# Second attention on chip: transposed projections in f32r parts, 32 rows per head, maximum units of the first own rows behind the last feed-forward tile

## The edit

q and k of the second attention are projected directly in transposed form (weights as the stationary operand, normalised rows as the moving one). The weight columns of a head stand twice side by side, so that a head owns 32 rows: 16 with the high f32r part and 16 with the low one of k (K_FULL), against Q_HIGH (high part of q in both halves) and Q_LOW. K_ONES has the high part of k in the first 16 rows of a head and ones in the others; Q_MAX has the low part of q and the negated maximum. Each product of scores is one pair of f32r products on 32 rows. Scores need no device memory. The down product of the last four tiles of the first feed-forward is interleaved with the first transposes, keys, queries and values (BESIDE_DOWN); all maximum units of the first own tile come after its last tile; PSUM banks are handed out by one plan. The weights of q and k are loaded twice in pieces of 16 columns during the first attention. Exponentials and value products go in pairs of key tiles.

```diff
-EARLY_MB = range(sum(1 for o, _, _ in UNITS_MB if o == 0))
-LATE_MB = range(len(EARLY_MB), len(UNITS_MB))
-AHEAD = 2
-RUNS_MB = [[n for n in LATE_MB if (n - LATE_MB[0]) * TILES // len(LATE_MB) == s] for s in range(TILES)]
-ORDER_MB = {unit: k for k, unit in enumerate([(g, n) for g in range(GROUPS_B) for n in EARLY_MB] +
-                                             [(g, n) for g in range(GROUPS_B) for n in LATE_MB])}
-FIRST_MB = GROUPS_B * len(EARLY_MB) + AHEAD * len(LATE_MB)
-
-
-def bank_mb(k):
-
-    return ((4, 5, 2, 3)[k % 4], k - 3) if k < FIRST_MB else (4 + k % 2, k - 1)
-
+EARLY_MB = [n for n, (o, _, _) in enumerate(UNITS_MB) if o == 0]
+LATE_MB = [n for n, (o, _, _) in enumerate(UNITS_MB) if o > 0]
+
+
+J_PAIRS = TILES // 2
+
+
+def attention_b_plan():
+
+    def pairs(g, units):
+        return [("S", g, n) for n in units[::2]]
+
+    def keys(c, g):
+        return [("K", c, g), ("Q", c, g)]
+
+    beside_down = keys(0, 0) + keys(0, 1) + [("D", 0, 0)] + keys(0, 2) + [("N", 0, 4)]
+    beside_down += [("D", 0, 1), ("V", 0, 0), ("V", 0, 1), ("X", 0, 4)] + keys(0, 3)
+    beside_down += [("N", 0, 5), ("D", 0, 2), ("V", 0, 2), ("X", 0, 5)] + [("N", 0, 6), ("D", 0, 3), ("X", 0, 6)]
+    rest = [("V", 0, 3)] + pairs(0, EARLY_MB) + [("N", 0, 7)] + pairs(1, EARLY_MB) + [("X", 0, 7)] + pairs(2, EARLY_MB) + keys(1, 0) + pairs(3, EARLY_MB)
+    late = [pairs(g, LATE_MB) for g in range(GROUPS_B)]
+    rest += late[0][:1] + keys(1, 1) + late[0][1:] + [("G", 0, 0)] + late[1][:1] + [("M", 0, 0)]
+    extra = {(0, 0): keys(1, 2), (0, 1): [("V", 0, 4), ("V", 0, 5)], (0, 3): [("V", 0, 6), ("V", 0, 7)], (0, 5): keys(1, 3),
+             (1, 4): [("R", 0, 0)], (1, 6): [("R", 0, 1)]}
+    pieces = 2 * J_PAIRS
+    for g in range(GROUPS_B):
+        more = (late[g + 1][1:] if g + 1 < GROUPS_B else [])
+        for j in range(pieces):
+            rest.append(("T", g, j))
+            rest += extra.get((g, j), [])
+            before, j2 = divmod(g * pieces + j - 3, pieces)
+            if before >= 0 and j2 % 2 == 0:
+                rest.append(("W", before, j2 // 2))
+            if more and j % 2 == 0:
+                rest.append(more.pop(0))
+                if not more:
+                    rest.append(("G", 0, g + 1))
+            if j == 1 and g > 0:
+                rest.append(("C", 0, g - 1))
+            if j == 3 and g > 0:
+                rest.append(("O", 0, g - 1))
+            if j == 7 and g + 1 < GROUPS_B:
+                rest += late[g + 2][:1] if g + 2 < GROUPS_B else []
+                rest.append(("M", 0, g + 1))
+    g = GROUPS_B - 1
+    rest += [("W", g, J_PAIRS - 1), ("C", 0, g), ("O", 0, g)]
+    return beside_down, rest
+
+
+BESIDE_DOWN, PLAN_B = attention_b_plan()
+FIRST_X = [("X", 0, t) for t in range(CHUNK)]
+ORDER_B = FIRST_X + BESIDE_DOWN + PLAN_B
+SCORES_B = {(g, n + i): 2 * k + i for k, (g, n) in enumerate([p[1:] for p in ORDER_B if p[0] == "S"]) for i in range(2)}
+
+
+def banks_b():
+
+    banks, before, user = {}, {}, {}
+    at, ring = 0, (0, 1)
+    for piece in ORDER_B:
+        if piece[0] in "XKQVRSMO":
+            n = 2 if piece[0] == "S" else 1
+            banks[piece] = [ring[(at + i) % len(ring)] for i in range(n)]
+            at += n
+            before[piece] = [user.get(b) for b in banks[piece]]
+            user.update({b: piece for b in banks[piece]})
+        if piece == FIRST_X[-1]:
+            at, ring = 2, tuple(range(6))
+        if piece == ("M", 0, 0):
+            at, ring = 0, (4, 5, 7)
+            before["T"] = [user[b] for b in range(HG)]
+    return banks, before
+
+
+BANKS_B, BEFORE_B = banks_b()
...
-        w_qkv_b = sb("w_qkv_b", [P, KC, 3 * DIM])
+        w_qk_b = sb("w_qk_b", [P, KC, 2, HEADS_B, 2 * DB])
+        w_v_b = sb("w_v_b", [P, KC, DIM])
...
+        Q_HIGH = sb("Q_HIGH", [P, GROUPS_B, OWN], F32R)
+        Q_LOW = sb("Q_LOW", [P, GROUPS_B, OWN], F32R)
+        Q_MAX = sb("Q_MAX", [P, GROUPS_B, OWN], F32R)
+        xnT_own = sb("xnT_own", [P, KC, OWN])
+        k_low = w_piece[:, :].bitcast(F32R)
+        neg_mb = sb("neg_mb", [P, OWN_TILES, P], F32R)
+        sb("attn_rest", [P, DIM])
+        xnT_b = [xnT, parts[:, :, :].rearrange("p u n -> p (u n)").bitcast(F32).rearrange("p (k t) -> p k t", k=KC)]
...
+            K_FULL = [ffn_sb("K_FULL0", [P, GROUPS_B, NT], F32R)]
+            K_ONES = [ffn_sb("K_ONES0", [P, GROUPS_B, NT], F32R)]
 
         with ExitStack() as att_b_ctx:
             def att_b_sb(name, shape, dt):
                 return att_b_ctx.enter_context(nc.sbuf_tensor(name, shape, dt))
 
-            QT_B = att_b_sb("QT_B", [P, GROUPS_B, HG, OWN], BF16)
-            KT_B = att_b_sb("KT_B", [P, CHUNKS, GROUPS_B, HG, NT], BF16)
-            PT_B = att_b_sb("PT_B", [P, 3, HG, OWN], F32)
+            PT_B = att_b_sb("PT_B", [P, 3, HG, 2, OWN], F32)
+            K_FULL.append(att_b_sb("K_FULL1", [P, GROUPS_B, NT], F32R))
+            K_ONES.append(att_b_sb("K_ONES1", [P, GROUPS_B, NT], F32R))
...
+        def free_banks(pe, piece):
+
+            for i, last in enumerate(BEFORE_B[piece]):
+                if last is None:
+                    bank = BANKS_B[piece][i]
+                    if bank < 2:
+                        pe.wait_ge(FFN[0].x_low, KC * CHUNKS)
+                    elif bank < 6:
+                        pe.wait_ge(FFN[0].h_ready, MC * CHUNKS)
+                    else:
+                        pe.wait_ge(FFN[0].x_added, TILES)
+                elif last[0] == "S":
+                    unit = BANKS_B[last].index(BANKS_B[piece][i])
+                    pe.wait_ge(ab.s_reduced, SCORES_B[last[1], last[2] + unit] + 1)
+                else:
+                    for sem, value in released(last):
+                        pe.wait_ge(sem, value)
...
+                def load_twice(k, kind):
+
+                    src = w_qkv_b_in[k * P:(k + 1) * P, kind * DIM:(kind + 1) * DIM].rearrange("p (h d) -> p h d", d=DB)
+                    for half in range(2):
+                        sp.dma_start(w_qk_b[:, k, kind, :, half * DB:(half + 1) * DB], src).then_inc(s_in.wb, 16)
...
-                store(range(UNITS_B.index(("q", 0)) + 1))
-                wait(sp, FFN[0].x_added, TILES)
-                load_queries(0, ab.early)
-                load_keys(0, 0, 1, ab.early)
-                load_keys(0, 1, GROUPS_B, ab.early1)
-                store(range(UNITS_B.index(("q", 0)) + 1, len(UNITS_B)))
-                load_queries(1, ab.loaded0)
-                load_keys(1, 0, 1, ab.loaded0)
-                load_keys(1, 1, GROUPS_B, ab.loaded1)
-
-                sp.wait_ge(s_in.ones_b, 2)
-                for g in range(GROUPS_B):
-                    load_max(s, g)
-
-            def load_max(s, g):
-                sp.wait_ge(s.mT_copied, g + 1)
-                sp.dma_start(QT_B[MAX_ROW:MAX_ROW + PARTS, g, :, :].rearrange("r h t -> r (h t)"),
-                             mT_b[:, :]).then_inc(s.m_loaded, 16)
+                    if 1 <= g <= 2 * KC:
+                        load_twice((g - 1) // 2, (g - 1) % 2)
...
+            def attention_b(s, q):
+                def keys(c, g):
+                    i = c * GROUPS_B + g
+                    act.wait_ge(q.k_full, i + 1)
+                    nc.scalar.activation(K_ONES[c][:, g, :], PS[:, BANKS_B["K", c, g][0], :], ACT.Identity,
+                                         bias=bias_ones[:, g:g + 1], scale=upper[:, 0:1]).then_inc(q.k_ones, 1)
+
+                def queries(o, g):
+                    i = o * GROUPS_B + g
+                    act.wait_ge(q.q_ready, i + 1)
+                    nc.scalar.activation(Q_HIGH[:, g, o * P:(o + 1) * P], PS[:, BANKS_B["Q", o, g][0], 0:P],
+                                         ACT.Identity, bias=bias_cols[:, 0, g:g + 1]).then_inc(q.q_high, 1)
+
+                def exponentials(g, n):
+                    pair, h0, bank = n // 2, n % 2 * 2, n % 2 * 2
+                    off = 2 * pair * OWN_ROWS
+                    wait(act, s.pv_done, J_PAIRS * g + pair - 2)
+                    act.wait_ge(s.st_ready, 2 * J_PAIRS * g + n + 1)
+                    src = PS[:, bank:bank + 2, :].rearrange("p h (j q) -> p (h j) q", j=2)
+                    dst = PT_B[:, (J_PAIRS * g + pair) % 3, h0:h0 + 2, :, :].rearrange("p h j q -> p (h j) q")
+                    nc.scalar.activation(dst[:, :, off:OWN], src[:, :, off:OWN], ACT.Exp,
+                                         scale=SCALE_B).then_inc(s.exp_done, 1)
+
                 def copy_o(g):
-                    wait(act, s.pv_done, TILES * (g + 1))
+                    act.wait_ge(s.pv_done, J_PAIRS * (g + 1))
                     wait(act, s.ot_ready, g)
                     nc.scalar.activation(o_sb[:, 0:OWN], PS[:, 6, 0:OWN], ACT.Copy).then_inc(s.o_copied, 1)
 
-                def copy_mT(g):
-                    wait(act, s.mT_ready, g + 1)
-                    wait(act, s.m_loaded, 16 * g)
-                    nc.scalar.activation(mT_b[:, :], PSB[0:PARTS * HG * OWN_TILES, 7, 0:P],
```

(303 more changed lines are left out.)

354 lines of the change are left out of this document (129 added, 225 removed).

## The computation

```python
def layernorm(x): return (x - x.mean(-1)) / sqrt(x.var(-1) + 1e-5)

# x: (2, 1024, 256) f32
x = x + attn_a(layernorm(x))     # 32 heads of 8, 8 kv heads, rope, causal softmax, @ wo
x = x + ffn(layernorm(x))        # silu(gate) * up, 1024 inner columns, @ w_down
x = x + attn_b(layernorm(x))     # below
x = x + ffn(layernorm(x))        # same weights
return x

def attn_b(X):                   # D = 256, H = 16 heads of d = 16
    scale = 1 / sqrt(sqrt(16))
    Q = (X @ Wq.T + bq).reshape(B, S, 16, 16) * scale
    K = (X @ Wk.T + bk).reshape(B, S, 16, 16) * scale
    V = (X @ Wv.T + bv).reshape(B, S, 16, 16)
    scores = einsum('bqhd,bkhd->bhqk', Q, K)
    scores = where(causal, scores, -inf)
    attn = softmax(scores)
    return einsum('bhqk,bkhd->bqhd', attn, V).reshape(B, S, D) @ Wo.T + bo
```

## The kernel as it stood

| | us |
|---|---|
| median of 3 runs (lowest, highest) | 553.9 (552.96, 553.99) |
| profiled execution, its own time | 554.62 |
| its span (slowest core, core 2) | 552.9 |
| spans of all cores | 544.2 to 552.9 |
| TensorE (PE) busy | 445.7 (81%) |
| VectorE (DVE) busy | 353.8 (64%) |
| ScalarE (ACT) busy | 279.3 (51%) |
| GpSimd (POOL) busy | 88.2 (16%) |

### One profiled run, no edit

One profiled execution on the slowest core, in us unless ns is written; L12 is line 12 of the kernel. 1 busy time (PEld: TensorE's weight loads), 2 busy tenths in 40 slices (PEclk: granted clock), 3 DMA queues, 4 the chain that ended last, 5 costly groups with the idle time before them and its releaser, 6 DMA issues.

```text
span 552.9 us, 8761 instructions; the slowest of 8 cores (544.2 to 552.9 us)
## 1 busy us (share of the span) xinstructions
PE 445.7 (81%) x3042; PEld 232.8 (42%) x3072; DVE 353.8 (64%) x1111; ACT 279.3 (51%) x423; POOL 88.2 (16%) x104
## 2 busy tenths in 40 slices
PE   0866868999999999999989998999764342488778
PEld 0432322333333333334324677889432100155577
DVE  3686879998989999999803465354555454453133
ACT  2572324566757676666776462161778201065532
POOL 9300110231414141404021000000500000000000
PEclk9895679999999999999999999999889566598879
DMA  7233101020101020110000000000014251000000
GB/s 189 74 92 102 52 21 32 7 72 5 60 20 56 21 53 26 39 38 4 0 3 1 1 1 0 1 1 1 15 43 92 82 111 67 21 3 3 1 2 19
DMA packets 27659, 19.75 MB, mean 36 GB/s; under 512 B 14560, under 2 KB 25696, under 8 KB 27424
## 3 DMA queue, kind: packets, MB, share of 16 engines
q1 hardware_dynamic: 26304, 18.74, 12.3%
q10 hardware_dynamic: 1312, 0.46, 0.3%
HBM read 14.65 MB, written 4.33 MB: 34 GB/s over the span
## 4 chain that ended last, share of the span: by engine, by line
PE 54%; DVE 17%; ACT 9%; DMA 9%; issue 8%; SPq 3%; ACTq 0%; DVEq 0%
PE PS L1329 15%; PE PS L1236 11%; PE PS L1203 8%; PE PS L1220 8%; DVE mx L861 5%; DMA KT_B<-scratch_k 4%; DVE masked L855 3%; DVE parts L749 2%; ACT parts L558 2%; PE PS L1458 2%; DMA w_qkv_a<-in_w_qkv_a 2%; PE PS L1446 2%; SPq L418 2%; PE PS L1244 2%; ACT attn_mem L562 1%
## 5 line engine op out<-in xcount | busy, mean ns | idle before, releaser
L613 ACT ACTIVATE work<-PS 128x1024 f32<-128x1024 f32 (+1 forms) x192 | 146.9, 811 | 84.6 <-PE PS L1220 83.4
L855 DVE CUSTOM_DVE_ANT_0 masked<-PS,mask_wide 128x128 bf16<-128x128 f32 (+3 forms) x256 | 112.8, 485 | 14.8 <-PE PS L1203 13.2
L1203 PE MATMUL PS<-KT,QT 96*128 96x512 bf16 (+3 forms) x384 | 111.2, 350 | 7.7 <-DVE mx L861 3.1
L1220 PE MATMUL PS<-QT,KT 128*128 128x512 bf16 (+3 forms) x360 | 87.9, 330 | 5.2 <-DMA QT<-mT 2.0
L861 DVE TENSOR_REDUCE mx<-PS 128x1 f32<-128x512 f32 x128 | 83.0, 684 | 7.8 <-PE PS L1203 7.2
L1236 PE MATMUL PS<-work,V 128*32 128x512 f32 (+3 forms) x768 | 82.8, 504 | 0.6 <-POOL work L513 0.2
L513 POOL TENSOR_SCALAR_AFFINE_SELECT work<-work 128x512 f32<-128x512 f32 x64 | 40.7, 635 | 224.3 <-ACT work L613 224.3
L1203 PEld LDWEIGHTS PS<-KT,QT 96*128 96x128 bf16 x384 | 32.5, 100 | 89.2 <-DVE mx L855 39.0
L1220 PEld LDWEIGHTS PS<-QT,KT 128*128 128x128 bf16 x384 | 35.3, 100 | 31.1 <-ACT work L613 7.0
L1432 PE MATMUL PS<-KT_B,QT_B 128*128 128x512 bf16 x42 | 19.4, 556 | 25.4 <-DMA KT_B<-scratch_k 24.3
L1329 PE MATMUL PS<-xnT_high,w_high 128*128 128x512 f32 (+1 forms) x96 | 35.9, 374 | 0.9 <-DVE xnT_low L803 0.6
(11 more groups left out here) (130 smaller groups left out, 691.3 us busy)
## 6 DMA issues: line engine op xcount, KB each, us to landing
scratch_a<-attn_mem SPq DMA_DIRECT2D x4, 512.0 KB, 3.3
w_piece<-in_w_gate_up SPq DMA_DIRECT2D x8, 256.0 KB, 2.5
QT<-scratch_a SPq DMA_DIRECT2D x16, 96.0 KB
scratch_k<-attn_mem SPq DMA_DIRECT2D x8, 192.0 KB, 3.6
KT_B<-scratch_k SPq DMA_DIRECT2D x2, 576.0 KB
x<-in_x SPq DMA_DIRECT2D x2, 512.0 KB, 8.9
QT<-scratch_a SPq DMA_DIRECT2D x16, 64.0 KB
w_piece<-in_w_down SPq DMA_DIRECT2D x4, 256.0 KB, 2.7
```

Of the source, the lines that this page charges most:

```text
L613: nc.scalar.activation(PT[:, step % 3, 2 * half:2 * half + 2, off:NT], PS[:, 2 * half:2 * half + 2, off:NT], ACT.Exp, scale=SCALE_A).then_ ...
L855: last = nc.vector.tensor_tensor_reduce(out=masked[:, (len(UNITS) * g + n) % 2, x0 * w:(x0 + 1) * w], in0=PS[:, bank, x0 * w:(x0 + 1) * w] ...
L1203: last = nc.tensor.matmul(dst, QT[0:MAX_ROW, g % 3, i // CHUNK, h, i % CHUNK * P:(i % CHUNK + 1) * P], KT[0:MAX_ROW, g, k0:k0 + w], start= ...
L1220: last = nc.tensor.matmul(PS[:, h, off:NT], KT[:, g, j * P:(j + 1) * P], QT[:, g % 3, c, h, off:NT], start=True, stop=True)
```

## A guess before measuring

Before, a ScalarE/VectorE chain over parts, then stores, DMA issues and a key load bounded the stretch to 476.2 us, neither TensorE nor VectorE alone. 385.6 + 15 + 24.7 + 53 + 30.5 = 509 us, range 492 to 528.

## On the chip

New time over old: 1.0156, so slower.

The changed kernel takes 562.4 us (561.3 to 563.8, 4 runs) against 553.9 us before: ratio 1.0156, 95% interval 1.0130 to 1.0183. It is slower by 8.4 us, where 509 us was forecast. Some executions of a kernel run slower than its others, with a lower granted clock on some cores; the medians and ratios here leave them out. The profiled execution's slowest core is core 1, span 560.7 us.

A forecast was written before the change was run, and what follows sets the result against it.

The forecast's parts named there:

- What was removed: From 385.6 to 481.9 us: parts, their transposes, stores and loads go, so the whole 96 us stretch is rebuilt from what is left.
- Keys and queries beside the down product: Key products and transposed tiles give TensorE some 15 us more beside the down product, so the down stage ends near 400.6.
- Maxima bound by VectorE: After the down stage VectorE bounds: 26 score tiles 19.5 us, other work about 5; 24.7 in the sum, transposed scores start near 425.
- The transposed stage: Transposed scores, 40 us before, now two f32r products on 32 rows per score: estimated 50 us, plus 3 for last output, reaching 478.
- The strongest way to the other side: Narrow f32r products cost several times their columns, heads do not overlap: transposed stage 100 us, first maxima delayed, about 560; slower 0.03.
- The end, 30 us: The rest after the last output, from 478 us on, stays at 30 us; the sum has 30.5.

## Review

### Why the prediction was wrong

The kernel was forecast at 509 us and takes 562.4: it is 8.4 us slower than before instead of 45 us faster.

**Main cause.** The stage of the transposed scores took 95 us where 53 were forecast: 42 of the 52 us by which the sum missed the profiled span. Its new score products use 32 rows of the array, and each four of them are followed by two mask products on 128 rows. TensorE stalls at each change of shape, 32 times in a group of heads, and its clock sits at 0.50 for the last three of four groups; in the last it is busy 18.29 of 18.4 us. Shown from both sides. With the mask products alone put on 32 rows too, the changed kernel took 540.9 us, 0.974 of the kernel before, and its last group 13.2 us instead of 18.4 at the same clock. With the score products on all 128 rows instead, and nothing else but the exponential's scale changed, it took 542.9 us at a clock of 1.00 from the second group on. With one small 32-row product put ahead of each key tile and each pair of maximum units of that kernel, it took 613.1 us, and its transposed stage 147 us instead of 79. Either repair turns the slower kernel into one faster than before. Neither reaches the forecast: the other part of the miss is that the work of the stage was priced too low.

**What was removed: right.** The prediction took out the parts, stores and loads between 385.6 and 481.9 us, and they are gone; no transfer stands in the chain there.

**Keys and queries beside the down product: nearly right.** Forecast end 400.6, measured 404.8 us.

**Maxima bound by VectorE, 24.7 us: 28.2 measured.** VectorE is busy 21.74 of them, but the f32 products of the second half's keys stand in the chain with 3.73 and 3.39 us, where the forecast had about 5 us for all that is not a maximum. It took 0.7 us for a product of 512 f32 columns, the mean of a group of rows. A key group is two such products (four records in the trace), and it took 1.81 us at full clock and 3.6 at half.

**The transposed stage, estimated at 50 us plus 3: the step that failed.** It took 95. The forecast took the stage before (40 us at a mean clock of 0.88) and the 120 ns of a 256-column f32r product of 128 rows at full clock. It assumed that the new products would see such a clock and could follow each other without a stall. Three parts of the 42 us can be told apart by the runs, though they do not simply add:
- the stall at each change of shape: with the masks on 32 rows the last group took 5.2 us less at the same clock, and the kernel 21.5 us less (562.4 to 540.9), part of it clock that was kept for longer;
- the half clock: in the kernel with the masks on 32 rows the second group took 15.0 us on a core at 0.84 and 20.8 on a core at 0.50. In the changed kernel four products of 128 columns took 0.37 us in the part of the first group that ran at 1.00, and 0.62 later;
- the work itself: even with 128 rows and the full clock in its last three groups the stage takes 79 us. Its first group alone is 31.8, since the keys and values of the second half are projected in it. Its last is 12.7 us where the kernel before had 10.4 (at 0.84), for a score is two f32r products instead of one bf16 product.

The price of one product was not far off: 0.37 us for four of 128 columns at full clock is 0.09 each, under the 0.12 of the forecast. What was far off is the count. An estimate by the forecast's own price: 128 score products more at 0.12 us are 15 us on top of the 40, and keys and values of the second half stand four times in the stage's chain, with 1.8 us each at full clock (3.6 for the two that ran at half), another 7: some 62 us and not 50, before any stall or half clock. Two terms of the written sum are also a little off from their text (24.7 for 19.5 and about 5, 30.5 for 30); this changes nothing.

**The strongest way to the other side.** The prediction named it: narrow products that cost several times their columns, heads that do not overlap, a stage of 100 us, about 560 us. The time came out so; of the mechanism, half. Narrow products do cost nearly as much as wide ones: at the half clock four of 256 columns took 0.80 us and four of 32 to 64 columns 0.54 to 0.56, an eighth to a quarter of the columns. But the heads do run two at a time, and what made the kernel slower than before is the stall at the change of shape and the clock, and the prediction priced neither. So the 560 us were in part luck. A slower kernel was given 3 in 100. The rows of before had the sign of a risk: a clock that was down to 0.58 in a stretch with little work, and 0.88 in the stage whose time was carried over.

**The end, 30 us: 32.8 measured** (527.9 to 560.7). The output projection ran at the half clock, 3.80 us for its four products instead of 1.99 before.

**Open.** Why products on 32 rows leave the clock at half is not shown. Whether they would hold it without any change of shape was not tried: the value products, 128 rows by 32 columns, stayed in all runs. In the run with the masks on 32 rows the clock fell from 0.82 in the first group to 0.50 in the last, and in the kernel before with 32-row scores and masks it was 0.50 throughout. Nor is it known why products of 128 rows x 512 columns ahead of the 32-row ones (597.4 us) brought the clock back only in parts; they also add changes of shape of their own, which may be why, but no run separates this.

### What to carry to other kernels

Before products are put on a strip of rows, look at which other products stand between them: a mask, a small transpose or a projection of another shape can stall TensorE (0.10 to 0.16 us at each change to the masks here) and can take the clock with it, and the same group of heads then takes 20.8 us instead of 15.0. Keep one shape for as long as possible, or pay for 128 rows: four times the rows in the same products was 19.5 us faster. A price read at full clock is carried over only with a reason why the new stage should have that clock. And multiply the price by the new count: a score that becomes two products doubles it.

### What was not expected of the hardware

- TensorE at 0.50 while the profile shows it busy for 99% of a stretch (18.29 of 18.4 us): busy time alone does not tell the clock.
- 88 products of 32 rows by 32 columns made a kernel 70 us longer.
- The same bf16 score products on 32 rows instead of 128 made the kernel before 45 us longer, 25.6 of them given back when its mask products had the same shape.
- An f32r product of 32 columns keeps TensorE busy for nearly as long as one of 256 (2.7 us against 3.5 for 16 of them); their weights load in 0.33 us at half clock.
